# Half of the state adds moved from VectorE to ScalarE and GpSimd, in a fused attention, state-space and expert kernel

## The diff under test

Of each batch's 64 adds to acc, the 30 of token blocks 1 and 3 of the states 0 to 14 are made by ScalarE (the block times C, from PSUM to a buffer in SBUF) and GpSimd (buffer added to acc). acc starts from u times D, made by TensorE with a diagonal matrix and copied by ScalarE; two VectorE instructions per channel group after the scan become one. B and C come from one projection, and C is then transposed by TensorE. u has one buffer. The loop over batches is unrolled, so semaphores are awaited against constants, and the slots in AT are renumbered. A one-hot step of the router is two instructions. In the expert stage GpSimd copies the token numbers of the next tile while the scatter of this one is under way.

```diff
+ADDS = [(s, t) for s in range(NS) for t in range(TT)]
+POOLED = [(s, t) for s, t in ADDS if t % 2 == 1 and s < NS - 1]
+KEPT = [at for at in ADDS if at not in POOLED]
...
-        u = sb("u", [P, 2, MC, T])
+        u = sb("u", [P, MC, T])
...
+        hTc = sb("hTc", [P, 2, DI])
...
-            with eng.Fori(0, NB // 2 - 2) as i:
-                turn(i * 2 + 1, 1)
-                turn(i * 2 + 2, 0)
-            turn(NB - 3, 1)
+            for b in range(1, NB - 2):
+                turn(b, b % 2)
...
+        def acc_before(eng, b, s, t):
+
+            if s == 0:
+                done(eng, "acc_init", b, t)
+            elif (s - 1, t) in POOLED:
+                done(eng, "acc_added", b, POOLED.index((s - 1, t)))
+            else:
+                done(eng, "acc_ready", b, KEPT.index((s - 1, t)))
...
             def scans(b, par, streams):          # GpSimd
+                def add_scaled(s, t):
+
+                    if (s, t) not in POOLED:
+                        return
+                    k = POOLED.index((s, t))
+                    done(pool, "scaled", b, k)
+                    acc_before(pool, b, s, t)
+                    g.tensor_tensor(acc[:, t, :], acc[:, t, :], hTc[:, k % 2, :], ALU.add).then_inc(S("acc_added"), 1)
...
                     g.tensor_tensor(dbu[:, n % 4, :], du[:, m, :], bbc[:, s % 4, :], ALU.mult).then_inc(S("dbu_ready"), 1)
+                    if n >= LAG + 2:
+                        add_scaled(*divmod(n - LAG - 2, TT))
...
             def scans(b, par, streams):          # ScalarE
+                def scale_state(s, t):
+
+                    if (s, t) not in POOLED:
+                        return
+                    k = POOLED.index((s, t))
+                    scan.filled(act, f"hT{s}.{t}", b)
+                    before(act, "acc_added", b, k - 1)
+                    f(hTc[:, k % 2, :], scan[f"hT{s}.{t}"][:, :], ACT.Copy, scale=cT[:, par, t, s:s + 1]).then_inc(S("scaled"), 1)
...
+                        f(acc[:, t, :], scan[f"uD{t}"][:, :], ACT.Copy).then_inc(S("acc_init"), 1)
...
                     f(db(n)[:, :], delta[:, par, m, :], ACT.Exp, scale=amat[:, m, s:s + 1]).then_inc(S("da_ready"), 1)
+                    if n >= LAG:
+                        scale_state(*divmod(n - LAG, TT))
...
-                    v.scalar_tensor_tensor(yT, u[:, par, m, :], dpar[:, m:m + 1], yT, ALU.mult, ALU.add).then_inc(S("y2_ready"), 1)
-                    done(dve, "y2_ready", b, m)
                     v.tensor_tensor(zs[:, par, m, :], yT, zs[:, par, m, :], ALU.mult).then_inc(S("y3_ready"), 1)
...
                 for k in range(2):
-                    for j in range(TT):
-                        last = v.tensor_scalar(ohb[:, k, j, :], iota8[:, :], f8[:, j, k:k + 1], None, ALU.is_equal)
...
+                    v.tensor_tensor(oh[:, k, bass.ds(b * TT, TT), :], iota8[:, :].unsqueeze(1).broadcast_to([P, TT, E]),
+                                    f8[:, :, k:k + 1].broadcast_to([P, TT, E]), ALU.is_equal)
...
                 def add_state(s, t):             # VectorE
 
+                    if (s, t) in POOLED:
+                        return
                     scan.filled(dve, f"hT{s}.{t}", b)
                     hT, c = scan[f"hT{s}.{t}"], cT[:, par, t, s:s + 1]
-                    if s == 0:
-                        v.tensor_scalar(acc[:, t, :], hT[:, :], c, None, ALU.mult).then_inc(S("acc_ready"), 1)
-                    else:
-                        done(dve, "acc_ready", b, (s - 1) * TT + t)
-                        v.scalar_tensor_tensor(acc[:, t, :], hT[:, :], c, acc[:, t, :], ALU.mult, ALU.add).then_inc(S("acc_ready"), 1)
+                    acc_before(dve, b, s, t)
+                    v.scalar_tensor_tensor(acc[:, t, :], hT[:, :], c, acc[:, t, :], ALU.mult, ALU.add).then_inc(S("acc_ready"), 1)
...
-                        last = mm(proj["xB"][0:NS, :], w_x[:, k, 0:NS], u[:, par, k, :], start=k == 0, stop=k == MC - 1)
+                        last = mm(proj["xBC"][0:2 * NS, :], w_x[:, k, :], u[:, k, :], start=k == 0, stop=k == MC - 1)
...
+                        last = tr(proj["cT"][:, t * 2 * NS:(t + 1) * 2 * NS], bs[:, t * P:(t + 1) * P], ident[0:2 * NS, 0:2 * NS])
...
+                            last = mm(scan[f"uD{t}"][:, m * P:(m + 1) * P], u[:, m, t * P:(t + 1) * P], ddiag[:, m, :], start=True, stop=True)
...
+                def tokens_of(k, i):             # GpSimd, expert stage
+                    pool.wait_ge(tagged[k], i + 2)
+                    g.tensor_copy(ids[:, k:k + 1], slot_tag[:, bass.ds(i * 2 + k, 1), 1:2].rearrange("p a c -> p (a c)").bitcast(u32))\
+                        .then_inc(ids_ready[k], 1)
+
+                tokens_of(0, 0)
                 with pool.Fori(0, SLOTS_T // 2) as t:
                     for k in range(2):
-                        pool.wait_ge(tagged[k], t + 2)
-                        g.tensor_copy(ids[:, k:k + 1], slot_tag[:, bass.ds(t * 2 + k, 1), 1:2].rearrange("p a c -> p (a c)").bitcast(u32))\
-                            .then_inc(ids_ready[k], 1)
                         pool.wait_ge(ids_ready[k], t + 1)
                         pool.wait_ge(ye_ready[k], t + 3)
                         pool.sem_inc(waited, 1)
                         g.indirect_dma_start(out, bass.IndirectOffsetOnAxis(ids[:, k:k + 1], 0), ye[:, k, :], None, compute_op=ALU.add)\
                             .then_inc(ye_out[k], 16)
+                        tokens_of(1 - k, t + k)
                         pool.wait_ge(ye_out[k], t * 16 + 16)
                         pool.sem_inc(ye_added[k], 1)
```

More of the change, by code:

```diff
@@ L123, in layers @@
         edge = sb("edge", [P, MC, TAPS - 1])
-        xb_b, xb_c = sb("xb_b", [NS, 1]), sb("xb_c", [P, NS])
+        xb_all = sb("xb_all", [2 * NS, 1])
         dt_b, dpar = sb("dt_b", [P, MC]), sb("dpar", [P, MC])
+        ddiag = sb("ddiag", [P, MC, P])
         alog, amat = sb("alog", [P, MC, NS]), sb("amat", [P, MC, NS])
@@ L158, in layers @@
         ch, sp = cs[:, 0:2, :], cs
-        u = sb("u", [P, 2, MC, T])
+        u = sb("u", [P, MC, T])
         delta, du = sb("delta", [P, 2, MC, T]), sb("du", [P, MC, T])
-        bs = sb("bs", [NS, T])
+        bs = sb("bs", [2 * NS, T])
         cT = sb("cT", [P, 2, TT, NS])
@@ L185, in layers @@
                   "router_step": ["lg_ready", "lmax_ready", "lsub_ready", "lsum_ready", "lrec_ready", "score_ready", "max_ready",
-                                  "idx_ready", "idxf_ready", "oh_ready", "sg1_ready", "sg2_ready"]}
+                                  "idx_ready", "idxf_ready", "sg1_ready", "sg2_ready"]}
         PLACE = {step: (group, i) for group, steps in SHARED.items() for i, step in enumerate(steps)}
@@ L202, in layers @@
                    b_stored=1, cT_ready=1, b_row0=4, b_row1=4, b_row2=4, b_row3=4, da_ready=UNITS, dbu_ready=UNITS,
-                   scan_done=UNITS, acc_ready=NS * TT, y2_ready=MC, y3_ready=MC, x3_ready=2, x3_stored=1, x4_ready=1,
+                   scan_done=UNITS, acc_init=TT, acc_ready=len(KEPT), scaled=len(POOLED), acc_added=len(POOLED), y3_ready=MC, x3_ready=2, x3_stored=1, x4_ready=1,
                    x4_stored=1, x4T_ready=DC, lexp_ready=1, sg_ready=1, routed=1,
@@ L235, in layers @@
         order = [(f"r4T{c}", ("r4T_ready", c)) for c in range(DC)] + [(f"in{m}", ("u_ready", m)) for m in range(MC)]
[L236 to L239, removed]
+        order += [("xBC", ("bs_ready", 0)), ("dt0", ("dt_raw", 0)), ("cT", ("cT_ready", 0)), (f"in{MC}", ("zs_ready", 0))]
+        for m in range(1, MC):
+            order += [(f"dt{m}", ("dt_raw", m)), (f"in{MC + m}", ("zs_ready", m))]
         for n, (name, *readers) in enumerate(order):
             proj.add(name, n % 2, *readers)
-        order = [(f"hT{s}.{t}", ("acc_ready", s * TT + t)) for s in range(NS) for t in range(TT)]
+        order = [(f"uD{t}", ("acc_init", t)) for t in range(TT)]
+        order += [(f"hT{s}.{t}", ("scaled", POOLED.index((s, t))) if (s, t) in POOLED else ("acc_ready", KEPT.index((s, t))))
+                  for s, t in ADDS]
         order += [(f"yT{m}", ("y3_ready", m)) for m in range(MC)]
@@ L254, in layers @@
         AT = dict(
[L255 to L263, removed]
+            yT=(0, 0, 0, 1), y=(1, 1, 2, 2), uD=(2, 2, 3, 3), acc0=(2, 2, 3, 3), out=(4, 8), x3=(6, 10), stats5=12, rstd5=12, x4=14,
+            x4T_pe=(15, 18), x4T=(17, 21), logit=23, lg=26, lexp=27, score=29, route=33, stats3=0, rstd3=0, res=1, r4=3, r4T_pe=5, r4T=6,
+            in_x=(9, 11, 16, 18), tap=(10, 13, 18, 20), conv=(12, 16, 20, 22), tanh=(13, 15, 20, 22), u=(15, 17, 22, 24), base=14,
+            xBC_pe=24, bs=26, cT_pe=29, cT=34, in_z=(32, 38, 44, 50), z=(34, 40, 46, 52), zs=(36, 42, 48, 54), dt_pe=(26, 34, 40, 46),
+            raw=(30, 38, 44, 50), sp_exp=(31, 40, 45, 51), sp_ln=54, delta=54, stats1=4, rstd1=3, xn=9, xT=(9, 12), xl=(11, 13),
+            scores=(13, 18, 22, 26), maxs=(18, 21, 25, 29), probs=(17, 20, 24, 28), probT_pe=(30, 33, 35, 37), probT=(32, 34, 36, 38),
```

(112 more changed lines are left out.)

1 line of the change is left out of this document (removed).

## What the kernel has to compute

```python
u = _silu(xc)                                   # (b, 512 tokens, 512 channels)
x_db = u @ x_proj_w.T + x_proj_b
B_ssm, C_ssm = jnp.split(x_db, 2, axis=-1)      # 16 states each
delta = jax.nn.softplus(u @ dt_proj_w.T + dt_proj_b)
A = -jnp.exp(A_log)
# per token i and state s:  h = exp(delta * A) * h + delta * u * B ;  y = sum over s of h * C
y = _selective_scan(u, delta, A, B_ssm, C_ssm)
y = y + u * D_param
y = y * _silu(z)
out = y @ out_proj_w.T + out_proj_b
...
w = scores * in_topk                            # two of eight experts
out = jnp.einsum('neh,ne->nh', expert_out, w) + shared_weight * shared
```

## Baseline

| what | value |
|---|---|
| time, median of 3 runs | 4386.55 us (4384.0 to 4389.27) |
| profiled execution's own time, its span | 4381.06 us, 4379.0 us |
| VectorE busy | 2952.1 us (67%) |
| TensorE matmul busy | 3174.5 us (72%) |
| GpSimd busy | 2117.5 us (48%) |
| ScalarE busy | 1690.8 us (39%) |
| mean granted TensorE clock | 0.826 of full speed |

### One profiled run, no edit

How to read it: one execution, slowest core, us unless ns; L and a number is a source line. 1 busy time by engine, 2 the same in 40 slices (tenths; PEclk the granted TensorE clock), 3 DMA queues, 4 the chain that set the end, 5 groups by cost and what they waited for, 6 DMA issues and landing times. The chain is left out here.

```text
span 4379.0 us, 53409 instructions
## 1 busy us (share of the span) xinstructions
PE 3174.5 (72%) x13468; PEld 2133.7 (49%) x13469; DVE 2952.1 (67%) x4737; ACT 1690.8 (39%) x3162; POOL 2117.5 (48%) x2180
## 2 busy tenths in 40 slices
PE   3575776766766667576675675766999998888887
PEld 1343444444444444344443444444677765555554
DVE  2489998998999999999899998995322222222221
ACT  2444454544544445444444454431111112222222
POOL 1356656566565665655656656662222222333333
PEclk7786877877878778677786877756999999999999
DMA  8001011110111101111011111112433322333332
GB/s 202 20 25 38 32 33 34 35 35 28 36 36 31 33 29 35 37 32 32 30 34 38 32 34 32 49 39 85 141 106 101 113 82 49 46 48 48 48 48 40
DMA packets 183385, 221.98 MB, mean 51 GB/s; under 512 B 20400, under 2 KB 142704, under 8 KB 183152
## 3 DMA queue, kind: packets, MB, share of 16 engines
q1 hardware_dynamic: 142832, 167.06, 12.7%
q0 software_dynamic: 25728, 34.75, 4.9%
q10 hardware_dynamic: 14592, 17.57, 1.2%
HBM read 140.92 MB, written 78.39 MB: 50 GB/s over the span
## 5 line engine op out<-in xcount | busy, mean ns | idle before, releaser
L477 POOL TENSOR_TENSOR dbu<-du,bbc 128x512 f32<-128x512 f32 x1024 | 1312.2, 1288 | 947.9 <-DVE h L846 941.5
L1012 PE MATMUL bank<-ident,h 128*128 128x128 f32 x4096 | 807.9, 335 | 744.7 <-DVE acc L836 707.2
L846 DVE TENSOR_TENSOR_SCAN h<-bank,dbu 128x512 f32<-128x512 f32 x1024 | 1239.0, 1211 | 98.6 <-PE bank L1012 70.0
L616 ACT ACTIVATE bank<-delta,amat 128x512 f32<-128x512 f32 x1024 | 703.9, 691 | 1277.7 <-DVE h L846 1266.1
L1012 PEld LDWEIGHTS bank<-ident,h 128*128 128x128 f32 x4096 | 579.6, 171 | 1079.3 <-DVE acc L836 877.1
L836 DVE SCALAR_TENSOR_TENSOR acc<-bank,cT,acc 128x512 f32<-128x512 f32 x960 | 693.1, 726 | 59.0 <-PE bank L1012 56.3
L1489 DVE SCALAR_TENSOR_TENSOR gg<-gt,bank 128x352 f32<-128x352 f32 x136 | 70.8, 521 | 560.3 <-ACT gt L1447 560.3
L1196 PE MATMUL bank<-xsT,weights 128*128 128x256 f32 (+1 forms) x1536 | 359.2, 388 | 9.9 <-DVE shg L1322 8.5
L1414 PE MATMUL bank<-w_gu,xeT 128*128 x1088 | 353.9, 468 | 1.4 <-ACT xeT L1443 1.4
L1196 PEld LDWEIGHTS bank<-xsT,weights 128*128 128x128 f32 (+1 forms) x1536 | 270.3, 182 | 95.0 <-issue 44.1
L932 PE MATMUL bank<-r4T,weights 128*128 128x512 f32 x512 | 285.4, 655 | 2.1 <-DVE u L743 1.3
(11 more groups left out here) (186 smaller groups left out, 4489.1 us busy)
## 6 DMA issues: line engine op xcount, KB each, us to landing
bbc<-b_scratch SPq DMA_DIRECT2D x256, 256.0 KB, 3.1
slots_in<-acc SPq DMA_DIRECT2D x68, 258.0 KB, 8.3
xe<-slots_in SPq DMA_DIRECT2D x136, 129.0 KB, 2.7
xrow<-x_scratch SPq DMA_DIRECT2D x128, 128.0 KB, 3.2
x<-in_x SPq DMA_DIRECT2D x16, 512.0 KB, 3.5
x_scratch<-base SPq DMA_DIRECT2D x16, 512.0 KB, 4.2
x_scratch<-x SPq DMA_DIRECT2D x16, 512.0 KB, 2.9
xs<-x_scratch SPq DMA_DIRECT2D x32, 256.0 KB, 3.2
```

The source lines that it names most:

```text
L477: g.tensor_tensor(dbu[:, n % 4, :], du[:, m, :], bbc[:, s % 4, :], ALU.mult).then_inc(S("dbu_ready"), 1)
L616: f(db(n)[:, :], delta[:, par, m, :], ACT.Exp, scale=amat[:, m, s:s + 1]).then_inc(S("da_ready"), 1)
L846: v.tensor_tensor_scan(h[:, s % 2, m, :], db(n)[:, :], dbu[:, n % 4, :], 0.0, ALU.mult, ALU.add)\
L1012: last = tr(scan[f"hT{s}.{t}"][:, m * P:(m + 1) * P], h[:, s % 2, m, t * P:(t + 1) * P], ident[:, :])
```

## Measured

Run time went down by 5.9%.

The kernel after takes 4129.04 us (median of 4 runs, 4122.98 to 4133.23) against 4387.91 us for the kernel before on the same chip: ratio 0.941, 95% interval 0.9394 to 0.9426, so 259 us less. The forecast was 4020 us, that is 367 us less, with a range of 3890 to 4150 us. The profiled execution has a span of 4120.9 us.

The account below looks back on a forecast made before the run. VectorE was taken to bound the batch stage before the change, GpSimd after it. 4386 us less 295 (batch stage) and 68 (expert stage) gave 4023 us; predicted 4020 us, range 3890 to 4150.

Parts of the forecast that it names:

- the batch stage: Batches over the scan: 179.6 us a batch falls to 160, 19.6 us x 15 batches, about 295 us gained.
- VectorE's busy time: Batch stage: 30 adds (21.8 us), four multiplies by D (2.9 us) and a shorter one-hot step take VectorE from 164 to 138.
- the one-hot step: Router step on VectorE in the batch stage: expected shorter, counted in the fall to about 138 us a batch.
- GpSimd's busy time: Batch stage: 30 adds at 1.29 us, 38.7 us more, bring GpSimd from 109 to about 148 us a batch.
- GpSimd is then the busiest engine, and the gain is what it leaves: Batch stage after the change: GpSimd, not VectorE's loss, sets the gain; about 92% busy, a batch of 160 us.
- The way to the other side: Batch stage: longer PE, ScalarE, GpSimd chain delays dbu; 185 us a batch, about 4400 us in all; unlikely, slower 0.05.
- The expert stage: Scatter-add chain: token copy and issue run beside the transfer; about half of 1.0 us a tile kept, 136 x 0.5 = 68 us.

## Review

### Why the prediction was right in direction and too large

The forecast was 4020 us, 367 us less than before; measured were 4129.04 us, 259 us less. Of the forecast gain 295 us were to come from the batch stage, which gave 166.5, and 68 us from the expert tiles, which gave 78. The time lies inside the stated range (3890 to 4150 us), near its slow end, but the step that set the forecast's size failed: what sets the pace after the change.

**The main cause of the gain.** Moving 30 of the 64 adds of a batch off VectorE is worth 148 us: with all adds put back on VectorE and the rest of the change kept, the kernel ran at 0.9747 of the kernel before instead of 0.941. Copying the token numbers ahead in the expert stage is worth 78 us (0.9587 with it put back), the unrolled loop 24 us (0.9465 with the loop put back). Each was measured alone; together they make 250 of the 259 us.

**VectorE's busy time: mis-sized.** The prediction took it from 164 to 138 us a batch; it came to 145.7. With and without the moved adds it differs by only 159.5 - 145.7 = 13.8 us, where 30 x 0.726 = 21.8 was priced. Two things are missing. First, some of VectorE's small instructions from SBUF to SBUF last as long as the GpSimd instruction beside them, a moved add or a product dbu: the router's copy of weights takes 1.18 us instead of 0.16, the subtraction 1.27 instead of 0.40, each of the two one-hot compares 1.25 instead of 0.19. That is 4 us a batch in these alone, and they are short again when GpSimd's adds work on 8 of 512 columns. So the one-hot step, which was to become shorter, went from some 1.5 us a batch before to 2.4. Scans (1.21 us) and the adds that read PSUM (0.73 us) are not stretched. The Trainium skill, "SBUF — State Buffer", section "Who interferes with whom", says that VectorE and GpSimd share one pair of SBUF ports under an exclusive lock, and that a VectorE instruction with at most one SBUF input and outside the two-port modes does not contend; the scans and adds of this trace agree, by those rows. The stretched subtraction and compares read two SBUF inputs; the copy reads one, and no run here shows in which mode it ran. Second, 21.8 us is a sum of profiled durations, and neighbours overlap: counted where no earlier VectorE instruction was still running, an add takes 0.65 to 0.66 us, so 30 of them some 19.5 us. The two make 6.3 of the 8.0 us between 21.8 and 13.8; the rest is spread over several other instructions.

**GpSimd's busy time: right.** About 148 us a batch was forecast, 146.2 measured.

**"GpSimd is then the busiest engine, and the gain is what it leaves", at 92%: the failed step.** The forecast put GpSimd at 92% of a batch of 160 us. GpSimd and VectorE came out level at 87% of a batch of 167.5 us, and the batch did not follow GpSimd's load: with 15 of the 64 adds moved instead of 30, GpSimd had 18 us a batch less to do and the batch was 4.9 us longer. The batch followed VectorE: 176.4, 172.4, 167.5 us with 0, 15, 30 adds moved, at 159.5, 153.6, 145.7 us of VectorE's busy time, so some two thirds of what VectorE sheds became gain. GpSimd sets the pace mainly in the last state of each batch, the last four scans, where in one batch it is busy 19.62 of 20.6 us and the scan waits for it. The 160 us a batch that was forecast for the whole change is what the kernel takes when GpSimd's adds cost nearly nothing: cut to 8 of 512 columns, 160.4 us a batch and 3997.59 us in all. That the two numbers agree is chance, as the forecast counted these adds in full. So 7.1 us a batch of what is missing are GpSimd's own adds: 3.5 us in VectorE's busy time and 3.6 us in waits, for the most part of scans for dbu. By ratios (0.941 to 0.9137) that is 120 us of the time. The Trainium skill, "Perfetto Trace Analysis", section "Optimizing Scalar/DVE Operations", warns that offloading between these two engines might not help because of the shared port. Here it did help, by 148 us, with 120 us more held back by GpSimd's adds, about half of it as busy time of VectorE.

**The way to the other side: did not occur.** The feared delay was that products stand behind adds that wait for ScalarE, at 185 us a batch; a batch took 167.5 us. GpSimd did wait for ScalarE, 108.9 us in 2100, but with its adds made two units later (nine units behind the products instead of seven) and a third buffer they no longer waited and the time stayed (ratio 0.9407 against 0.941): the wait was slack.

**The expert stage: right in size, not in reason.** Some 1.0 us a tile, the copy and the 0.83 us of issue behind it, was to run beside the transfer, and half of it was to be kept, because TensorE would be full. The pitch of the scatters, from one to the next, went from 5.50 to 4.92 us, 0.58. But from one landing to the next transfer only 0.38 us went (1.49 to 1.11 us on average): the largest piece of the issue, 0.53 us, stands in the chain of waits before and after. The rest is a shorter transfer, 4.02 to 3.81 us, which was not forecast and which no run explains. TensorE is busier (706 of 760 us), but in the chain of waits it has 0% of the span, and the scatter's transfer has 12%: what holds the rest is still the transfer with the 0.9 to 1.3 us from one landing to the next transfer, not TensorE. That 0.5 us came close was luck.

**What stays open.** VectorE idles 15 to 24 us a batch in every one of these kernels. In the kernel after, the largest part before scans is for ScalarE's exponentials (99.3 us in all), and before its adds VectorE waits 64.8 us for transposed blocks. No run took these waits away. Nor was GpSimd's work at the end of the batch moved by itself.

### What to carry to other kernels

Price an offload on both sides: what the relieved engine loses by its busy time, not by the sum of durations, and what it pays for the helper's work beside its own, which shows here as small SBUF-to-SBUF instructions that grow to the duration of the helper's. An engine that is at 87% on average can still set the pace in the one stretch where its other duties cluster, so look at its busy share by stretches before adding work to it. And a wait that names the helper (here 8.8 us a batch for ScalarE) proves nothing until it is taken away; this one was slack.

### What the runs showed of the hardware

A copy of 8 columns on VectorE went from 0.16 to 1.18 us when GpSimd ran its 1.27 us adds beside it. GpSimd's instructions are longer too where VectorE works on SBUF: its four adds of the softplus parts, beside VectorE's quantisation steps, take 1.95 us each in the kernel after, for the same 128x512 form that takes it 1.27 to 1.29 us for acc and dbu. In the kernel before they took 1.49 us: there two of the four stood beside these steps (1.71 us) and two mostly beside scans and adds that read PSUM (1.27 us). Scans with one input in PSUM kept their 1.21 us in every kernel.
